# Moving the borders between the three parts of an on-chip sort, with a third counting unit per round

## The edit

Part 0 has 22 rounds instead of 28, part 1 has 45 instead of 39, part 2 stays at 37. Part 0's count takes 17 full units and a last one of three times four tiles, where it took 22 and a last one of two times four. Part 1's 60 units (52 before) of 12 tiles are counted in rounds 2 to 21, three in a round, in its first three steps; before they were counted in rounds 2 to 27, two in a round, in its first and third step. The count tiles of part 1 are a ring of three for that, and a unit waits for the one three before it. Part 0 is scanned in chunks of 88 columns (112 before), part 1 in chunks of 90 (78 before), in as many rounds as before; the pieces in which chunks are loaded and stored are resized to match.

```diff
--- before.py
+++ after.py
@@ -32,7 +32,7 @@
 
     PH = 3
     LAST = PH - 1
-    PRS = [28, 39, 37]
+    PRS = [22, 45, 37]
     R = [n * J * K for n in PRS]
     BASE = [0, PRS[0], PRS[0] + PRS[1]]
     COL0 = [0, R[0], R[0] + R[1]]
@@ -51,21 +51,30 @@
     SQ = UQ - HQ
     CU = R[0] // (UQ * K)
     LQ = R[0] // K - CU * UQ
-    assert 0 < LQ <= UQ and CU % 2 == 0
+    assert 0 < LQ <= UQ
     UF = CU + 1
 
 
     CQ = [0, 3, 2]
+    CR = [0, 3, 2]
     CB = [0] + [R[ph] // (CQ[ph] * K) for ph in (1, 2)]
     CN = [0, UF, UF + CB[1]]
-    CB0 = [0] + [BASE[ph] - CB[ph] // 2 for ph in (1, 2)]
-    assert all(CB[ph] * CQ[ph] * K == R[ph] and CB[ph] % 2 == 0 for ph in (1, 2))
+    CB0 = [0] + [BASE[ph] - CB[ph] // CR[ph] for ph in (1, 2)]
+    assert all(CB[ph] * CQ[ph] * K == R[ph] and CB[ph] % CR[ph] == 0 for ph in (1, 2))
+
+    def unit_of(ph, j):
+
+
+        if CR[ph] == 3:
+            return j if j < 3 else None
+        return None if j % 2 else j // 2
+
     assert CB0[1] >= SINGLE // J == 2 and CB0[2] > BASE[1]
 
 
 
 
-    CH = [112, 78]
+    CH = [88, 90]
     CP = [4, 2]
     NC = [R[a] // CH[a] for a in range(LAST)]
     SHARE = [2 * F // (CP[a] * J) for a in range(LAST)]
@@ -75,8 +84,8 @@
     assert SCAN1[0] <= BASE[2] and SCAN1[1] + 3 <= ROUNDS
     KB = [0, 2 * NC[0], 2 * NC[0] + 2 * NC[1]]
 
-    LR = [28, 39]
-    SR = [14, 13]
+    LR = [22, 45]
+    SR = [11, 15]
 
     PARTS = [44, 126, 126, 126, 126, 44]
     NP2 = len(PARTS)
@@ -108,7 +117,7 @@
 
     XG = 7
     XB = NT // XG + 1
-    assert XB - 1 <= CB[1] // 2 and (XB - 1) * XG == NT
+    assert XB - 1 <= CB[1] // CR[1] and (XB - 1) * XG == NT
 
     rows_dram = [nc.dram_tensor(f"sorted_rows{h}", [ROWS[h], W], f32, kind="Internal").ap() for h in range(PH)]
 
@@ -225,9 +234,14 @@
             return sflat[:, at[0] - words:at[0]]
 
         iotak32 = early(P * K).bitcast(i32).rearrange("p (n k) -> p n k", k=K)
-        cn_lo = early(UQ * P * K).bitcast(bf16).rearrange("p (b q n k) -> p b q n k", b=2, q=UQ, k=K)
-        QH = max(HQ, LQ, CQ[1])
-        cn_hi = early(QH * NT * K).bitcast(bf16).rearrange("p (b q n k) -> p b q n k", b=2, q=QH, k=K)
+        QH = max(HQ, LQ)
+        QB = max(2 * UQ, 3 * CQ[1])
+        lo_flat = early(QB * P * K // 2).bitcast(bf16)
+        hi_flat = early(QB * NT * K // 2).bitcast(bf16)
+        cn_lo = lo_flat[:, 0:2 * UQ * P * K].rearrange("p (b q n k) -> p b q n k", b=2, q=UQ, k=K)
+        cn_hi = hi_flat[:, 0:2 * QH * NT * K].rearrange("p (b q n k) -> p b q n k", b=2, q=QH, k=K)
+        cn1_lo = lo_flat[:, 0:3 * CQ[1] * P * K].rearrange("p (b q n k) -> p b q n k", b=3, q=CQ[1], k=K)
+        cn1_hi = hi_flat[:, 0:3 * CQ[1] * NT * K].rearrange("p (b q n k) -> p b q n k", b=3, q=CQ[1], k=K)
         sg = early(SQ * K * NT).bitcast(bf16).rearrange("p (b t n) -> p b t n", b=2, t=SQ * K)
         g1 = sflat[:, 0:NT * 2 * F].rearrange("p (t f) -> p t f", t=NT)
 
@@ -617,11 +631,11 @@
                                                iotak[:, 0:width, :].unsqueeze(1).to_broadcast([P, m, width, K]),
                                                ALU.is_equal)
 
-            def count_unit(u, b, c, m, mh, wait=True, late_unit=False):
+            def count_unit(u, b, c, m, mh, wait=True, ph=0):
 
                 if wait:
-                    v.wait_ge(s_cnt, u - 1)
-                lo, hi = (cn2_lo, cn2_hi) if late_unit else (cn_lo, cn_hi)
+                    v.wait_ge(s_cnt, u - (2 if ph == 1 else 1))
+                lo, hi = ((cn_lo, cn_hi), (cn1_lo, cn1_hi), (cn2_lo, cn2_hi))[ph]
                 hots(lo[:, b, 0:m, :, :], 0, P, c, m)
                 if not wait and b == 0:
                     v.wait_ge(s_kh, 1)
@@ -824,11 +838,11 @@
                         prepare(s + 2, (j + 2) % J, first_round and j + 2 < J)
                     if split:
                         split_keys(1, j)
-                    if count is not None and j % 2 == 0:
+                    if count is not None and unit_of(count[0], j) is not None:
                         ph, c = count
-                        n = 2 * c + j // 2
-                        count_unit(CN[ph] + n, (CN[ph] + j // 2) % 2, COL0[ph] + CQ[ph] * K * n, CQ[ph], CQ[ph],
-                                   late_unit=ph == LAST)
+                        b = unit_of(ph, j)
+                        n = CR[ph] * c + b
+                        count_unit(CN[ph] + n, b, COL0[ph] + CQ[ph] * K * n, CQ[ph], CQ[ph], ph=ph)
                     if scan is not None:
                         scan_step(scan, J * (i - SCAN0[scan]) + j)
                     if single:
@@ -929,7 +943,7 @@
             with v.Fori(0, XB - 1) as m:
                 sort_round(CB0[1] + m, count=(1, m))
                 add_b2(m)
-            with v.Fori(XB - 1, CB[1] // 2) as m:
+            with v.Fori(XB - 1, CB[1] // CR[1]) as m:
                 sort_round(CB0[1] + m, count=(1, m))
 
             starts(1)
@@ -1061,8 +1075,8 @@
             clear(pN)
             clear(pS)
 
-            def count_quads(b, quads, counts, late_unit=False):
-                lo, hi = (cn2_lo, cn2_hi) if late_unit else (cn_lo, cn_hi)
+            def count_quads(b, quads, counts, ph=0):
+                lo, hi = ((cn_lo, cn_hi), (cn1_lo, cn1_hi), (cn2_lo, cn2_hi))[ph]
                 for q in quads:
                     for k in range(K):
                         last = mm(counts, lo[:, b, q, :, k], hi[:, b, q, :, k], start=False, stop=True,
@@ -1156,10 +1170,11 @@
                         matches(s + 1, (j + 1) % J, False)
                     places(s, j, 2, first)
                     places(s, j, 3, first)
-                    if count is not None and j % 2 == 0:
+                    if count is not None and unit_of(count[0], j) is not None:
                         ph, c = count
-                        t.wait_ge(s_oh1, CN[ph] + 2 * c + j // 2 + 1)
-                        count_quads((CN[ph] + j // 2) % 2, range(CQ[ph]), pN, ph == LAST).then_inc(s_cnt, 1)
+                        b = unit_of(ph, j)
+                        t.wait_ge(s_oh1, CN[ph] + CR[ph] * c + b + 1)
+                        count_quads(b, range(CQ[ph]), pN, ph).then_inc(s_cnt, 1)
 
             t.wait_ge(s_castc, 4)
             transposes(0, 0, True)
@@ -1184,14 +1199,14 @@
             t.wait_ge(s_pick, K * SINGLE - 1)
             for i in range(SINGLE // J, CB0[1]):
                 sort_round(i)
-            with t.Fori(0, CB[1] // 2) as m:
+            with t.Fori(0, CB[1] // CR[1]) as m:
                 sort_round(CB0[1] + m, count=(1, m))
 
             seed(1)
             clear(pN)
             with t.Fori(BASE[1], CB0[2]) as i:
                 sort_round(i)
-            with t.Fori(0, CB[2] // 2) as m:
+            with t.Fori(0, CB[2] // CR[2]) as m:
                 sort_round(CB0[2] + m, count=(2, m))
 
             seed(2)
```

## The program it belongs to

```python
row = edge_index[0]                                  # src, 212,500 values below 12,500
seg_sum = jax.ops.segment_sum(edge_attr, row, num_segments=N)
seg_max = jax.ops.segment_max(edge_attr, row, num_segments=N)
cnt = jax.ops.segment_sum(jnp.ones((E, 1)), row, num_segments=N)
seg_mean = seg_sum / jnp.maximum(cnt, 1.0)
seg_max = jnp.where(cnt > 0, seg_max, 0.0)
h = jnp.concatenate([seg_sum, seg_max, seg_mean, u[batch]], axis=1)
h = jax.nn.relu(h @ W1 + b1)
x = layernorm(x + h @ W2 + b2)
```

## Baseline

| | before |
|---|---|
| time, median of 3 runs | 2445.99 us (2445.97 to 2447.67) |
| profiled execution: its own time, its span | 2446.67 us, 2444.8 us |
| PE matmul busy | 1758.7 us (72%) |
| DVE busy | 1540.6 us (63%) |
| ACT busy | 1230.6 us (50%) |
| POOL busy | 1794.3 us (73%) |
| chain that ended last | POOL 43%, issue 24%, DMA 10%, PE 9%, DVE 9%, ACT 2% |
| costliest group of POOL | L511, 1629 indirect scatters, 961 ns each |

### One profiled run, no edit

How to read it: one execution, slowest core, us unless ns; L and a number is a source line. 1 busy time by engine, 2 the same in 40 slices (tenths; PEclk the granted TensorE clock), 3 DMA queues, 4 the chain that set the end, 5 groups by cost and what they waited for, 6 DMA issues and landing times.

```text
span 2444.8 us, 50274 instructions
## 1 busy us (share of the span) xinstructions
PE 1758.7 (72%) x12453; PEld 1384.5 (57%) x12453; DVE 1540.6 (63%) x7790; ACT 1230.6 (50%) x3975; POOL 1794.3 (73%) x1886
## 2 busy tenths in 40 slices
PE   7887777788777777787777767677786777710187
PEld 6666666666565655666666656565565566510154
DVE  9655554444466666666665457667676667549577
ACT  8554454455444455445545445444454445428722
POOL 0777777777777777777777777777777777777675
PEclk8887777776777688657777767766667656765555
DMA  3111111111315434543443224464555554447522
GB/s 74 24 26 26 26 26 26 26 26 26 89 27 118 94 64 104 117 97 69 96 87 72 42 70 89 107 136 112 131 116 128 119 125 107 94 139 288 181 50 48
DMA packets 584463, 209.37 MB, mean 86 GB/s; under 512 B 541295, under 2 KB 571306, under 8 KB 583098
## 3 DMA queue, kind: packets, MB, share of 16 engines
q1 hardware_dynamic: 524794, 170.62, 29.6%
q0 software_dynamic: 59584, 37.97, 7.3%
HBM read 87.26 MB, written 121.17 MB: 85 GB/s over the span
## 4 chain that ended last, share of the span: by engine, by line
POOL 43%; issue 24%; DMA 10%; PE 9%; DVE 9%; ACT 2%; POOLq 1%; ACTq 0%; DVEq 0%; SPq 0%
POOL sorted_rows L511 39%; DMA sorted_rows<-feat,pos 7%; DVE sc L787 4%; POOL sc L568 4%; DMA feat<-in_edge_attr 3%; PE banks L1133 3%; PE banks L1125 2%; ACT table L1281 2%; DVE sc L616 1%; PE banks L1114 1%; PE banks L1112 1%; PE banks L1104 1%; DVE picked L734 1%; PE banks L1134 1%; POOLq L509 1%
## 5 line engine op out<-in xcount | busy, mean ns | idle before, releaser
L511 POOL DMA_INDIRECT sorted_rows<-feat,pos x1629 | 1565.0, 961 | 497.7 <-issue 464.6
L1133 PE MATMUL banks<-table,work 128*128 128x98 f32 x3328 | 933.1, 373 | 1.3 <-DVE picked L720 1.3
L1125 PE MATMUL banks<-work 128*128 128x98 bf16 x1664 | 445.9, 268 | 461.8 <-ACT table L1281 461.5
L734 DVE SCALAR_TENSOR_TENSOR picked<-banks,work 128x98 f32<-128x98 f32 x1632 | 325.0, 255 | 643.7 <-PE banks L1134 639.1
L1133 PEld LDWEIGHTS banks<-table,work 128*128 128x128 f32 x3328 | 716.8, 266 | 1.6 <-DVE picked L720 1.5
L1125 PEld LDWEIGHTS banks<-work 128*128 128x128 bf16 x1664 | 204.7, 123 | 682.9 <-ACT table L1281 678.6
L1281 ACT ACTIVATE table<-banks 128x98 f32<-128x98 f32 x1664 | 422.9, 254 | 161.1 <-PE banks L1125 149.9
L787 DVE TENSOR_TENSOR_SCAN sc<-banks,xs 128x79 f32<-128x79 f32 (+3 forms) x1920 | 488.7, 327 | 2.1
L1134 PE MATMUL banks<-work,earlier 128*128 128x98 bf16 x1664 | 448.1, 269 | 0.0
L1272 ACT ACTIVATE earlier<-banks 128x512 bf16<-128x512 f32 x416 | 248.4, 597 | 353.2 <-PE banks L1114 350.8
L1268 ACT ACTIVATE loT<-banks 128x512 bf16<-128x512 bf16 x416 | 246.2, 592 | 150.4 <-PE banks L1104 135.4
(11 more groups left out here) (170 smaller groups left out, 1519.6 us busy)
## 6 DMA issues: line engine op xcount, KB each, us to landing
scanned_pairs<-sc SPq DMA_DIRECT2D x96, 416.0 KB
scanned_pairs<-sc SPq DMA_DIRECT2D x64, 448.0 KB
sorted_rows<-feat,pos POOLq DMA_INDIRECT x1661
feat<-in_edge_attr SPq DMA_DIRECT2D x415, 64.0 KB
xs<-sorted_rows SPq DMA_DIRECT2D x32, 643.5 KB, 5.5
scanned_rows<-sc SPq DMA_DIRECT2D x4, 4032.0 KB
xs<-sorted_rows SPq DMA_DIRECT2D x32, 462.0 KB, 5.6
xs<-sorted_rows SPq DMA_DIRECT2D x4, 2079.0 KB, 15.7
```

The costliest lines, as they stand in the source:

```text
L511: g.indirect_dma_start(rows_dram[ph], bass.IndirectOffsetOnAxis(pos[0:parts, j, k:k + 1], 0), feat[0:parts, j, k, :], None).then_inc(s_sca ...
L734: nc.vector.scalar_tensor_tensor(out=picked[:, k, :], in0=pG[:, j % 2, k * NT:(k + 1) * NT], scalar=1.0, in1=oh_hi[:, j, :, k], op0=ALU.mu ...
L1125: mm(C, oh_lo[:, j, :, k], oh_hi[:, j, :, k], start=False, stop=True, skip_group_check=True).then_inc(s_C, 1)
L1133: mm(row, loTf[:, j % 2, k, :], table[:, k % 2, :], start=True, stop=False)
```

## On the chip

New time over old: 0.9955, so close to no change.

| | before | after |
|---|---|---|
| time, median of 6 runs each, side by side | 2445.98 us | 2435.35 us |
| ratio, with its 95% interval | | 0.9955 [0.9942, 0.9967] |
| profiled execution: its span | 2444.8 us | 2432.9 us |
| PE matmul busy | 1758.7 us | 1798.2 us |
| DVE busy | 1540.6 us | 1541.0 us |

The kernel became 10.6 us faster. A second measurement side by side gave 2437.27 us against 2445.93 us, a ratio of 0.9963 [0.9949, 0.9976].

The account below looks back on a forecast made before the run. Part 0's counting (VectorE, ScalarE nearly level) bounds the stretch before the rounds, GpSimd's scatters the sort from there. Five units less (11.2 us), 0.55 us back: 2446.0 - 10.6 + 0.5 = 2435.9 us, range 2432 to 2441.5 us.

Parts of the forecast that it names:

- The price of the units: Ahead of the rounds: five full counting units go at 2.24 us of VectorE each, 11.2 us; the last unit grows by 0.55 us.
- Rounds that keep GpSimd's pace give and take nothing: First rounds to sort's end: GpSimd sets the pace, 48 or 49 scatters per 60 us; their number does not change.
- the prediction's 1.25 us: From the first rounds to the end of the sort: GpSimd's time per scatter, whatever the other engines do.
- the prediction's 51.5 us: Scans in part 2's window: VectorE's 44.7 us of 60, if all grew by 90 / 78; still hidden.
- The strongest way to the other side: Part 0's rounds: TensorE's clock falls below 0.66, each round 0.7 us over 20 us, 14 us in 20; 2449 us; slower 0.06.
- The room: Rounds: ScalarE waits 24.2 us in eight rounds for scatters, 3.0 us a round; the third unit's 1.3 us of TensorE fits.
- a border reached with less lead: Border after the shortened lead: an allowance of 0.5 us added to the forecast time.

## Looking back

### Why the prediction was right, and where the small terms went

**The main cause: the count ahead of the first scatter is shorter.** Until the first scatter GpSimd, which sets the pace later, has no scatter to start, and from then on it works at a nearly even pace to the last one. The change takes five full counting units out of that stretch. The first scatter starts at 51.2 us instead of 62.6 us, 11.4 us earlier, and the kernel is 10.6 us faster. With five units put back into the changed kernel, borders, three-unit rounds and scan chunks left as they were, the first scatter starts at 62.1 us and the time is 2442.8 us; with ten, 74.0 us and 2455.4 us, against 2435.4 and 2437.3 us in two measurements with none, whose profiles start the first scatter at 51.2 us and 53.0 us.

**The price of the units was right.** The prediction took 5 x 2.24 us of VectorE for them and gave 0.55 us back for the last unit's third quad, 10.6 us in all. VectorE's last count one-hots end, and the next work begins, at 55.39 us before and at 44.54 us after, 10.85 us. The first unit also starts 0.16 us earlier (6.90 and 6.74 us), because keys are split for 352 columns and not 448. The remaining 0.6 us to 11.4 us lie between the last one-hots and the first scatter, in the chain that seeds the table, and they are no gain of the change: that chain holds matmuls, and its length goes with the clock that happens to be granted there. It took 6.7 us at 0.89, 0.93 and 1.00, 7.2 us at 0.74 and 8.2 us at 0.50, over eight profiles. The kernel before was caught at 0.74, the kernel after once at 0.89 and in its second measurement at 0.50; there the first scatter came at 53.0 us, 9.6 us earlier than before, although the one-hots had ended 10.55 us earlier.

**That the total fits to 0.6 us is in part luck.** The forecast was 10.6 us less ahead of the scatters and 0.5 us more behind, 2435.9 us. The profiles show 11.4 us less, 1.0 us more and, behind the last scatter, 1.5 us less that nobody forecast; the second measurement gave 2437.3 us, and the runs of the kernel after spread from 2433.8 to 2438.5 us.

**"Rounds that keep GpSimd's pace give and take nothing" held.** The prediction said that such rounds cost nothing, whatever the other engines do. Scatters come every 1.263 us after the change (median) and every 1.264 us before it; the prediction's 1.25 us was a count in windows. A third unit put into the rounds of the kernel before, with nothing else changed, gave 2447.8 us, a ratio of 1.0005 [0.9996, 1.0014], although it adds 1.7 us of VectorE and 12 matmuls to each of 26 rounds. In its profile those 26 rounds took 2.2 us more than before, of which 2.0 us are longer scatters, explained below. The same holds for the scans of part 1, whose chunks grew from 78 to 90 columns: 48 scatters in the window of 1740 to 1800 us, at a granted clock of 0.56. From 1560 to 2040 us GpSimd starts 381 scatters before and after, while VectorE's busy time rises from 41.3 to 43.9 us in every 60 us; the prediction's 51.5 us was an upper bound.

**The strongest way to the other side did not come, for a reason that runs against it.** The prediction feared that more matmuls in a round make the granted clock fall further from 0.66, so that a round comes out 0.7 us longer and the time is 2449 us. The clock rose. Over 120 to 480 us the mean was 0.77 before, 0.85 after, 0.96 with 36 more matmuls in a round and 0.97 with 72 more, while TensorE's busy share went from 79% to 80%, 83% and 86%. The clock has two levels, 1.2 and 2.4 GHz, and in these rounds a busier TensorE was granted the higher one for more of the time, so part of the added work paid for itself: the third unit put into the kernel before brought 215 more matmuls in those 360 us, 23 us at the 0.107 us that one took before, and TensorE's busy time rose by 3.4 us only. The Trainium skill, "TensorE: Matmul & The Clock Gate", section "What's actually happening", says that "the default state is throttled, and activity releases the throttle"; this row of four runs agrees with it.

**The room was read from a wait, and the wait is no measure of room.** The prediction read ScalarE's wait for free rows, 24.2 us in the 160 us from 480 us on, as 3.0 us of room in a round against the 1.3 us of TensorE that the third unit needs. In the 160 us from 300 us on the same wait is longer, in the kernel before and in the kernel after (us in total, times, longest):

```profile
ACT feat L1287 <- DMA sorted_rows<-feat,pos: 38.6, 32, 1.8
```

```profile
ACT feat L1302 <- DMA sorted_rows<-feat,pos: 35.5, 32, 1.8
```

That would be 4.8 us and 4.4 us a round. Measured by loading TensorE, the room that is left is about 1.7 us: 36 more matmuls in a round made the kernel 26.3 us slower and 72 more 86.4 us. The wait isn't all room: it comes in pieces, the units sit in three steps of four, and only a few steps are buffered; which of these counts most was not tried. With the third unit's 1.3 us the room had been about 3.0 us before, by the same estimate. The prediction's 3.0 us agrees with that by luck, as another window of the same trace gives 4.8 us. Its conclusion, that 1.3 us fits, held.

**What came back within the rounds, 1.0 us, has two visible parts.** The prediction allowed 0.5 us for a border reached with less lead, and had no term for the first of the two.

The first is a collision that nobody moved on purpose. In 14 rounds of part 0 VectorE adds a bias into the residual rows, an operation of 0.63 us with two inputs in SBUF. In the kernel after, on GpSimd and on VectorE:

```profile
301.22 1.29 POOL L525 DMA_INDIRECT sorted_rows<-feat,pos  x1 [0.30 <-issue]
```

```profile
301.06 0.63 DVE L930 TENSOR_TENSOR xn<-xn,b2b 128x448 f32 x1
301.68 0.69 DVE L628 TENSOR_TENSOR work<-work,banks 128x512 bf16<-128x512 bf16 x2
```

The scatter takes 1.29 us instead of 0.96 us when it starts while such an add runs. It waits for the add: in the eight profiles 51 steady scatters started 0.06 to 0.40 us behind an add's start, and every one of them ended 1.45 to 1.47 us behind that start, so the sooner a scatter begins within an add, the longer it takes (1.37 us at 0.08 us, 1.21 us at 0.25 us). Scatters that began before an add, or within 0.03 us of its start, took 0.95 to 0.99 us, and the add took 0.67 to 0.69 us where the two began within 0.03 us. Among the steady scatters of part 0, ten were long after the change, 3.6 us together, all ten beside such an add; before it were six, 1.9 us together, all six beside an add. That is 1.7 us of the rounds' time, set by how the two queues happen to lie. With five units put back only three were long (0.9 us), with ten units put back ten (3.0 us), with the third unit in the kernel before eleven (3.9 us). So the run with five units back had 2.7 us less of it than the kernel after, most of the 3 us by which it fell short of its forecast. The Trainium skill, "SBUF — State Buffer", section "Who interferes with whom", says that a VectorE instruction with two SBUF inputs contends with a GpSimd instruction that reads SBUF; these traces agree. That the adds are the cause was not tried by moving them; it rests on these common ends in the traces.

The second part is the border between part 1 and part 2. Two gaps stand there in every profile. At the first scatter of round 73 it is 2.5 us before and after; at that of round 69, where the first chunk of part 1's scan starts, it is 1.4 us before and 2.6 us after. The sum is 3.9 us before, 5.1 us in all profiles with the new borders and full pace, and 3.6 us with the third unit in the old borders. The chunk has 90 columns instead of 78, but that alone isn't the reason: with 36 and 72 more matmuls in the rounds of part 0 the chunks have 90 columns too, and the gap at round 69 was 1.9 us and 1.3 us. The cause stays open.

**What stays open.** The two parts add up to 2.9 us where the rounds took 1.0 us more; the rest is the pace itself, 1 ns less in each of 1,660 scatters, for which no row gives a reason. The end behind the last scatter took 272.4 us instead of 273.9 us. No code differs there, and the six later profiles gave 271.9 to 274.7 us, so this isn't counted as a gain.

### What to carry to other kernels

First find the stretch in which the pacing engine has not yet begun: a microsecond taken out there reaches the end, while work moved into the paced stretch is free as long as the pacing engine keeps its interval. Read the pace itself (scatters in a window, the interval from start to start) and not the busy shares of the others. How much more the paced stretch can hold is best measured by a dose of dummy work in two sizes; an in-order engine's wait for buffers gave 4.4 us where the doses left 1.7 us, and 3.0 or 4.8 us in two windows of one trace.

### What the runs showed of the hardware

- The granted TensorE clock rose with the load in the same rounds (120 to 480 us): 0.77 with 24 count matmuls in a round, 0.83 to 0.86 in five profiles with 36, 0.96 with 72, 0.97 with 108.
- A short serial chain with matmuls in it, the seeding of the table, took 6.7 us at a granted clock of 0.89, 7.2 us at 0.74 and 8.2 us at 0.50. The same kernel met 0.89 in one execution and 0.50 in another, so its first scatter moved by 1.8 us (0.3 us of it ahead of the chain) without any change.
- A GpSimd indirect scatter of 128 rows took 0.96 us, and 1.05 to 1.40 us when it started 0.06 to 0.40 us into a VectorE f32 add of 128x448 with both inputs in SBUF (0.63 us); it then ended 1.46 us behind the add's start. Of the kernel after's steady scatters 296 started while VectorE ran a one-hot, which reads one input from PSUM, and none of these took over 1.05 us (median 0.96 us).
- With five units put back ahead of the rounds the two queues met differently, with 0.9 us of such collisions instead of 3.6 us. The effect of a small change on this kernel is uncertain by that much; each number is from one profile.
